# One attention unit's products ordered apart, some float32 products made bf16, and the routing work given other places

### Which function is being tuned?

```python
x = x + xattn(layernorm(x), ctx, ctx)      # 32 blocks of 128 tokens, width 128, 16 heads of 8
x = x + moe(layernorm(x))                  # 8 experts of 512, the 2 best for each token

# xattn: scores = q k^T / sqrt(8), causal mask, softmax, times v, times w_o, + b_o
# moe:   logits = x gate^T; top 2; softmax over the two
#        sum of we * ((silu(x wg^T) * (x wu^T)) wd^T)
```

### What does the change do?

- PE: the scores of unit u+1 are formed before the wait for the maxima of u; the turned scores of u stay behind it.
- The maxima and the identity that turns them are bf16. The output bias, a float32 product of 128x128 with the identity, becomes one product of bf16 rows (three bf16 parts of the bias, made once on POOL).
- `mv2` has two buffers, so the moments of the next group no longer wait for the inverse root of the present one.
- The normalised rows are written by one ACT instruction in place of two, after the unit's exp, and each of the four row buffers has its own semaphore for its scatters.
- The pieces of the routing get other units. In the expert stage three results are scattered early (at slots 7, 8, 14) where before eight were (every second slot from 4), and the buffers of weighted results are 8 in place of 4.

```diff
-YR = 4
+YR = XR                       # 8
+EARLY = 3
 def u_count(q):
-    return 8 * q + 21 if q < NQ - 1 else SLOT + 11
+    return 8 * q + 23 if q < NQ - 1 else SLOT + 11
 def u_rank(q):
-    return 8 * q + 22 if q < NQ - 1 else SLOT + 13
+    return 8 * q + 25 - q // (NQ - 2) if q < NQ - 1 else SLOT + 13
 def u_scatter(q, i):
-    return (8 * q + 25 if q < NQ - 1 else SLOT + 15) + i
+    if q == NQ - 2:
+        return SLOT + (9, 10, 12, 13)[i]
+    if q == NQ - 3:
+        return SLOT + (2, 3, 5, 5)[i]
+    return 8 * q + (27, 28, 30, 31)[i] if q < NQ - 1 else SLOT + 15 + i
+def u_result(j):
+    return SLOT + (7, 8, 14)[j]
...
-        negx = sb("negx", [P, 2, P])
+        negx = sb("negx", [P, 2, P], BF16)
-        mv2 = sb("mv2", [P, 4, 2])
+        mv2 = sb("mv2", [P, 2, 4, 2])
...
-                if u >= SLOT + 4 and (u - SLOT) % 2 == 0:
-                    j = (u - SLOT - 4) // 2
+                for j in due(u, u_result, EARLY):
                     add(j, j % XR, j % YR, 0)
...
-                pe.matmul(M1[:, PROJ:PROJ + P], identf[:], bob[:], start=True, stop=False)
+                pe.matmul(M1[:, PROJ:PROJ + P], onesb[:], bobr[:], start=True, stop=False)
...
                 aside(u)
+                if u + 1 < NU:
+                    after(pe, s_pr, u - 1)
+                    for a in range(4):
+                        for i in range(2):
+                            mask(u + 1, i, a, maskS)
+                    for g in range(HG):
+                        for i in range(2):
+                            mm = score(u + 1, i, g, False)
+                    mm.then_inc(s_sc, 1)
                 if u < NU:
                     pe.wait_ge(s_nm, u + 1)
-                    pe.transpose(M1[:, MAXT:MAXT + P], negx[:, u % 2, :], identf[:]).then_inc(s_mT, 1)
-
-                if u + 1 < NU:
-                    after(pe, s_pr, u - 1)
-                for a in range(4):
-                    for i in range(2):
-                        if u + 1 < NU:
-                            mask(u + 1, i, a, maskS)
-                        if u < NU:
+                    pe.matmul(M1[:, MAXT:MAXT + P], negx[:, u % 2, :], identb[:], start=True, stop=True).then_inc(s_mT, 1)
+                    for a in range(4):
+                        for i in range(2):
                             mask(u, i, a, maskT)
-                for g in range(HG):
-                    for i in range(2):
-                        if u + 1 < NU:
-                            mm = score(u + 1, i, g, False)
-                        if u < NU:
+                    for g in range(HG):
+                        for i in range(2):
                             score(u, i, g, True)
-                if u + 1 < NU:
-                    mm.then_inc(s_sc, 1)
-                if u < NU:
                     shift(u)
...
-                for k in range(2):
-                    ins = act.activation(rows[:, q % 2, i, k, 0:P], x[:, b, :], ACT.Identity,
-                                         scale=y2[:, i:i + 1], bias=nmr[:, i:i + 1])
+                act.activation(rows[:, q % 2, i, :, 0:P], x[:, b, :].unsqueeze(1).to_broadcast([P, 2, P]), ACT.Identity,
+                               scale=y2[:, i:i + 1], bias=nmr[:, i:i + 1]).then_inc(s_rows, 1)
...
                 dve.wait_ge(s_x2, b + 1)
-                after(dve, s_inv, q)
+                after(dve, s_inv, q - 1)
                 dve.bn_stats(st2[:, i, :], x[:, b, :]).then_inc(s_ra, 1)
```

More of the change, by code:

```diff
@@ L93, in u_tokens @@
 def u_tokens(q):
-    return 8 * q + 16 if q < NQ - 1 else SLOT + 6
+    return 8 * q + 17 if q < NQ - 1 else SLOT + 8
 def u_rows(b):
-    return 2 * b + 14 - b % 4 if b < NB - 4 else SLOT + 5 + b % 4 // 2
+    return 2 * b + 15 - b % 4 if b < NB - 4 else SLOT + 5 + b % 4 // 2 * 2
 def u_turn(b):
-    return 2 * b + 15 - b % 4 if b < NB - 4 else SLOT + 7
+    return 2 * b + 17 - b % 4 if b < NB - 4 else SLOT + 8
 def u_logits(b):
-    return 2 * b + 16 - b % 4 if b < NB - 4 else SLOT + 9
+    return 2 * b + 18 - b % 4 if b < NB - 4 else SLOT + 9
 def u_choose(q, half):
-    return 8 * q + 18 + 2 * half if q < NQ - 1 else SLOT + 10
+    return 8 * q + 20 + 2 * half if q < NQ - 1 else SLOT + 10
 def u_count(q):
-    return 8 * q + 21 if q < NQ - 1 else SLOT + 11
+    return 8 * q + 23 if q < NQ - 1 else SLOT + 11
 def u_rank(q):
-    return 8 * q + 22 if q < NQ - 1 else SLOT + 13
+    return 8 * q + 25 - q // (NQ - 2) if q < NQ - 1 else SLOT + 13
 def u_place(q):
-    return 8 * q + 24 if q < NQ - 1 else SLOT + 14
+    return 8 * q + 26 - q // (NQ - 2) if q < NQ - 1 else SLOT + 14
 def u_scatter(q, i):
-    return (8 * q + 25 if q < NQ - 1 else SLOT + 15) + i
+    if q == NQ - 2:
[5 more added lines that the diff above has]
+    return SLOT + (7, 8, 14)[j]
 def due(u, when, count):
@@ L184, in build @@
         ident4 = sb("ident4", [P, P], BF16)
+        identb = sb("identb", [P, P], BF16)
+        bobs = sb("bobs", [P, 2, P], BF16)
+        bobr = sb("bobr", [P, P], BF16)
         sel = sb("sel", [P, HG, P], BF16)
@@ L247, in build @@
         xtl = after_q[:, 5120:5120 + 2 * TW].rearrange("p (n t) -> p n t", n=2)
-        yw = after_q[:, 6144:6144 + 2 * YR * TW].bitcast(F32).rearrange("p (n h d) -> p n h d", n=YR, h=2)
+        yw = kc[:].rearrange("p g t -> p (g t)")[:, 0:2 * YR * TW].bitcast(F32).rearrange("p (n h d) -> p n h d", n=YR, h=2)
         sg = after_q[:, 8192:8192 + 2048].bitcast(F32).rearrange("p (n c) -> p n c", n=2)
@@ L274, in build @@
         done = tb1[:, 368:377]
-        yin = kc[:].rearrange("p g t -> p (g t)")[:, 0:16 * GT].bitcast(F32).rearrange(
+        yin = after_q[:, 0:16 * GT].bitcast(F32).rearrange(
             "p (n k b d) -> p n k b d", n=4, k=2, b=GB)
@@ L302, in build @@
             "lo_ready", "v_ready", "stacked_psum", "stacked_act", "stacked_dve")]
+        s_bias = sem("out_bias_rows")
         s_spare_pool, s_spare_dve = sem("spare_pool"), sem("spare_dve")
@@ L311, in build @@
             "rank_psum", "rank_copied", "position_chain", "positions_ready", "pad_tile_ready", "tok_ready")]
-        s_scat = [sem("scattered_0"), sem("scattered_1")]
+        s_scat = [[sem(f"scattered_{r}_{i}") for i in range(4)] for r in range(2)]
         (s_t1, s_tab1, s_tot, s_tab, s_padw, s_dump) = [sem(n) for n in (
@@ L358, in _ @@
             sp.wait_ge(s_tab1, 1)
-            sp.wait_ge(s_scat[0], 128 * ((QT + 1) // 2))
-            sp.wait_ge(s_scat[1], 128 * (QT // 2))
+            for i in range(4):
+                sp.wait_ge(s_scat[0][i], 32 * ((QT + 1) // 2))
+                sp.wait_ge(s_scat[1][i], 32 * (QT // 2))
             for j in range(K1):
@@ L368, in _ @@
             for r in range(2):
-                sp.wait_ge(s_scat[r], 128 * NQ // 2)
+                for i in range(4):
+                    sp.wait_ge(s_scat[r][i], 32 * NQ // 2)
             for j in range(K1, 2 * XR):
@@ L412, in _ @@
             pool.memset(pre[:], 0.0)
+            pool.memset(bobr[:], 0.0).then_inc(s_bias, 1)
             pool.memset(ebig[:], math.e)
@@ L443, in _ @@
             pool.memset(rows[:].rearrange("p r j k c -> p (r j k) c")[:, :, P + 2:RW], 0.0)
+            pool.wait_ge(s_set, 3)
+            pool.tensor_copy(bobs[:, 0, :], bob[:]).then_inc(s_bias, 1)
+            pool.wait_ge(s_bias, 2)
+            pool.tensor_tensor(bob[:], bob[:], bobs[:, 0, :], ALU.subtract).then_inc(s_bias, 1)
+            pool.wait_ge(s_bias, 3)
+            pool.tensor_copy(bobs[:, 1, :], bob[:]).then_inc(s_bias, 1)
+            pool.wait_ge(s_bias, 4)
+            pool.tensor_tensor(bob[:], bob[:], bobs[:, 1, :], ALU.subtract).then_inc(s_bias, 1)
+            pool.wait_ge(s_bias, 5)
+            pool.tensor_copy(bobr[0:1, :], bobs[0:1, 0, :]).then_inc(s_bias, 1)
+            pool.wait_ge(s_bias, 6)
+            pool.tensor_copy(bobr[32:33, :], bobs[32:33, 1, :]).then_inc(s_bias, 1)
+            pool.wait_ge(s_bias, 7)
+            pool.tensor_copy(bobr[64:65, :], bob[64:65, :]).then_inc(s_bias, 1)
             NW = 7
@@ L472, in inverse_root @@
                 pool.wait_ge(s_nw, c + 5)
-                pool.tensor_tensor(t2[:], y2[:], mv2[:, :, 0], ALU.mult).then_inc(s_nw, 1)
+                pool.tensor_tensor(t2[:], y2[:], mv2[:, q % 2, :, 0], ALU.mult).then_inc(s_nw, 1)
                 pool.wait_ge(s_nw, c + 6)
@@ L479, in tokens @@
                 ring = q % 2
-                after(pool, s_scat[ring], 128 * (q // 2))
+                for i in range(4):
+                    after(pool, s_scat[ring][i], 32 * (q // 2))
                 for k in range(2):
@@ L512, in scatter @@
                         out=slots[:, :], out_offset=bass.IndirectOffsetOnAxis(ap=posi[:, ring, k, i:i + 1], axis=0),
-                        in_=rows[:, ring, i, k, :], in_offset=None).then_inc(s_scat[ring], 16)
+                        in_=rows[:, ring, i, k, :], in_offset=None).then_inc(s_scat[ring][i], 16)
             def add(j, ring, par, earlier):
@@ L528, in _ @@
                     down_low(u // 3 - 1)
```

(37 more changed lines are left out.)

### Where does the old version spend its time?

The page is one execution under the profiler, slowest core; times in us unless marked ns, Lnnn a source line. Parts: engine busy times, 40 slices in busy tenths (PEclk is TensorE's granted clock), DMA queues, the critical chain, the costliest instruction groups (busy, mean ns, idle before and its releaser), DMA issues.

```text
span 531.9 us, 19074 instructions
## 1 busy us (share of the span) xinstructions
PE 407.3 (77%) x7130; PEld 320.9 (60%) x7131; DVE 353.8 (67%) x784; ACT 294.5 (55%) x692; POOL 258.7 (49%) x365
## 2 busy tenths in 40 slices
PE   0647767799979797979797959689789989999400
PEld 0313433577767585757575748577678878989400
DVE  4896677478777776768696655567566666666335
ACT  1224547567867474747464757336567767776300
POOL 2699950023343737373646575777244344444410
PEclk9967889699998989998899989899899999999955
DMA  9433322000000101010002201214322122220069
GB/s 265 152 99 100 117 85 105 2 4 4 4 4 9 39 14 33 14 34 19 28 20 69 63 26 53 62 62 133 87 63 57 48 60 60 60 63 32 30 193 290
DMA packets 38684, 35.40 MB, mean 67 GB/s; under 512 B 4208, under 2 KB 33776, under 8 KB 38480
## 3 DMA queue, kind: packets, MB, share of 16 engines
q1 hardware_dynamic: 31184, 19.08, 13.0%
q0 software_dynamic: 5696, 13.64, 7.7%
q10 hardware_dynamic: 1728, 1.60, 1.0%
HBM read 21.55 MB, written 12.75 MB: 64 GB/s over the span
## 4 chain that ended last, share of the span: by engine, by line
PE 31%; POOL 16%; issue 16%; DVE 14%; DMA 14%; ACT 4%; SPq 3%; ACTq 1%; DVEq 1%; POOLq 0%
DMA ys<-qc,early 9%; POOL slots L511 7%; PE M L664 5%; PE M L667 3%; POOL ys L521 3%; PE R L787 3%; PE R L634 2%; DVE rden L1122 2%; PE M L575 2%; PE R L773 2%; DMA kc<-ys 2%; DVE early L1069 2%; PE M L578 2%; PE R L642 2%; PE R L774 2%
## 5 line engine op out<-in xcount | busy, mean ns | idle before, releaser
L521 POOL DMA_INDIRECT ys<-qc,early x78 | 77.6, 994 | 83.9 <-DMA ys<-qc,early 45.4
L1115 DVE TENSOR_REDUCE negx<-R 128x8 f32<-128x1024 f32 x64 | 78.0, 1219 | 29.5 <-PE R L642 29.2
L1307 DVE TENSOR_TENSOR pr<-vz,pr 128x512 f16<-128x512 f32 x78 | 54.2, 694 | 50.0 <-ACT pr L974 49.9
L974 ACT ACTIVATE pr<-vz 128x512 f16<-128x512 f32 x78 | 49.1, 629 | 52.1 <-DVE vz L1302 50.9
L511 POOL DMA_INDIRECT slots<-rows,posi x64 | 64.5, 1007 | 23.7 <-issue 18.5
L954 ACT ACTIVATE pr<-R 128x1024 f32<-128x1024 f32 x64 | 65.9, 1029 | 13.0 <-PE R L652 11.7
L1302 DVE SCALAR_TENSOR_TENSOR vz<-R,qc 128x512 f32<-128x512 f32 x78 | 53.6, 687 | 20.7 <-ACT qc L969 11.5
L787 PE MATMUL R<-wdx,pr 128*128 x936 | 61.3, 224 | 4.0 <-DVE pr L1307 3.9
L787 PEld LDWEIGHTS R<-wdx,pr 128*128 128x128 f16 x936 | 57.2, 101 | 6.2 <-issue 5.0
L664 PE MATMUL M<-pr,vz 128*32 128x128 f32 x1024 | 56.1, 293 | 3.5 <-DVE oT L1128 1.9
L667 PE MATMUL M<-pr,oz 128*32 128x128 f32 x1024 | 54.3, 285 | 0.0
(11 more groups left out here) (197 smaller groups left out, 1026.1 us busy)
## 6 DMA issues: line engine op xcount, KB each, us to landing
early<-slots SPq DMA_DIRECT2D x39, 132.0 KB, 2.3
kc<-ys SPq DMA_DIRECT2D x16, 256.0 KB, 4.6
x<-in_x SPq DMA_DIRECT2D x4, 512.0 KB, 8.6
ctxT<-in_ctxT SPq DMA_DIRECT2D x8, 256.0 KB, 3.4
rows<-in_wgT POOLq DMA_DIRECT2D x4, 512.0 KB, 4.5
rows<-in_wuT POOLq DMA_DIRECT2D x4, 512.0 KB, 4.2
wdx<-in_wdT SPq DMA_DIRECT2D x1, 2048.0 KB, 8.3
out<-x SPq DMA_DIRECT2D x8, 256.0 KB, 4.5
```

The source lines that it names most:

```text
L521: pool.indirect_dma_start(out=ys[:, :], out_offset=bass.IndirectOffsetOnAxis(ap=xt[:, ring, h, P:P + 1].bitcast(I32), axis=0), in_=yw[:, p ...
L1115: dve.tensor_reduce(negx[:, half, 64 * half:64 * half + 64].rearrange("p (i w) -> p i w", i=2)[:, :, 0:HG], R[:, 2 * (u % 3):2 * (u % 3) + ...
L1307: dve.tensor_tensor(hidl[:, 2 * par + hf], hid[:, 2 * par + hf], hidh[:, 2 * par + hf], ALU.subtract).then_inc(s_hl, 1)
```

### How fast was the old version?

| what | value |
|---|---|
| median of 3 runs | 535.46 us (534.21 to 536.48) |
| the profiled execution | 533.74 us, span 531.9 us |
| busy in the span | PE 407.3, DVE 353.8, ACT 294.5, POOL 258.7 us |
| first product of a unit's scores to the last | 95.5 to 293.6 us |
| busy from 120 to 200 us | PE 70.6, DVE 60.5, ACT 56.4, POOL 34.8 us of 80 |
| a POOL scatter into `slots` (line 511) | 64 instructions, mean 1007 ns; 0.30 us of issue between two |
| a POOL scatter of results (line 521) | 78 instructions, mean 994 ns |
| granted clock, mean of the run | 0.907 of full speed |

### What happened to the run time?

New time over old: 1.0276, so slower.

The changed kernel takes 550.59 us (median of 4 runs, 549.45 to 551.93) against 535.97 us on the same chip: ratio 1.0276, interval 1.0234 to 1.0319. It is slower by 14.6 us.

A forecast was written before the change was run, and what follows sets the result against it. No engine was taken as full in the attention: PE and DVE wait for one another in a ring. Attention, counted at -6 us, and expert stage, -9 us, together gave -15 us: 520 us, range 507 to 533 us.

The forecast's parts named there:

- the sum of the attention: Attention, 198 us for 64 units: 26 - 15 - 23 = -12 us, counted as -6 because the waits overlap.
- 26 us for the order: PE in the attention: two halves apart, each on two groups of rows, cost some 0.4 us more a unit.
- 15 us won by bf16 products: PE in the attention: turned maxima in bf16 win an estimated 10 us, the bias product 5 us.
- 23 us won by waits that go: Attention: 13 us of PE's waits, and most of the 12 us behind the inverse root, come back.
- the 9 us that the expert stage was to win: Expert stage: PE waits three times, 13.8 us, for POOL's count before the rank; counted as -9 us.
- 4.9 us for the maxima: PE in the attention: idle time for the maxima, counted among the 13 us of PE's waits to win.
- 8.0 us for the normalised outputs: PE in the attention: idle time for `oT`, which was to come earlier; counted among PE's 13 us.
- DVE's wait for the inverse root: Attention: DVE idles 11.8 us for POOL's inverse root; this wait was to go.
- The one that was to come later by two slots: Expert stage: the rank of the group before the last comes two slots later; part of the -9 us.
- The last one, which was to go: Expert stage: POOL has 8 early indirect DMAs instead of 14, about 1.3 us each, so the last count's wait goes.
- The rival to the forecast: PE limits the attention, the order costs its full 26 us, postponed result scatters move waits to later tiles: 543 us; slower 0.09.

### Why was the prediction wrong?

The kernel got 14.6 us slower (535.97 to 550.59 us) where 15 us faster was forecast. **The main cause is PE's new order: with the old order put back alone in the changed kernel it takes 514.0 us in place of 550.6, so the order costs 36.6 us, and all the rest of the change gains 21 us.** Within the order it is above all one place: the product that turns the maxima (the turning product) now stands between two halves of 16 products each, the masks and scores of unit u+1 and the turned ones of unit u. The step that failed is the sum of the attention, "26 - 15 - 23": 26 us for the order, 15 us won by bf16 products, 23 us won by waits that go (-12 us, of which it counted 6). It had the order's cost too small, the waits that the order would bring back too large, and the clock at nothing. A second step failed as well, the 9 us that the expert stage was to win.

- *The cost of the order, forecast at about 0.4 us a unit, 26 us.* From the first of these products to the shift behind them it took 0.61 us with the old order and 1.17 us with the new one (medians on full clock): 0.56 us a unit, 36 us over 64 units. The forecast's reason was that the halves no longer run side by side on four groups of rows. With the halves written one after the other, but both behind the turning product, the chip overlapped them in part by itself: the section took 0.85 us, the attention was only 4.5 us longer than with the old order (166.3 against 161.8 us), and the kernel took 517.3 us. What costs is the turning product between them. It uses the whole array, and no product of the second half starts ahead of it. It starts 0.146 us after the last 32-row product, where those start in pairs 0.05 to 0.06 us apart, and the next 32-row product starts 0.162 us after it. With it between the halves, but the wait ahead of both, the attention took 186.7 us, 20.4 us more than with it ahead of both; 9.5 us more of half clock are in that. The Trainium skill, "TensorEngine Tiling (Array Packing)", Key Properties, says that changing the tiling mode drains the engine; the gaps of 0.146 and 0.162 us fit that. The prediction did not count these changes.

- *The waits, forecast to give 23 us back.* 13 us of them were said to be PE's: 4.9 us for the maxima and 8.0 us for the normalised outputs. The 8.0 us are idle time of the weight loads; the products themselves waited 1.9 us for these outputs, so PE had 6.8 us to win. Against the old order in the changed kernel, where PE waits 5.4 us for the maxima and 9.3 us for the outputs, the new one does save 11.9 us (0.9 and 1.9 us are left). That is 0.19 us a unit against 0.56: net 0.37 us, and four units on full clock do take 11.6 us in place of 10.0, 0.40 us each. That this net equals the 0.4 us that were forecast before the waits came off is luck. Nor was the wait's place worth anything: with the wait ahead of the scores again and nothing else moved, four units took the same 11.4 and 11.8 us. The other 10 us of the 23 were DVE's wait for the inverse root, which is treated below.

- *The clock, left out.* In both kernels the granted clock falls to half (1.2 GHz) near 95 us, as the attention begins, after 13 us in which PE was busy for 9. With the old order the full clock came back after 10.2 us; in the changed kernel only after 37.5 us, though PE was busy 36.5 of them. It fell once more, for 13.7 us, at 276 us, when PE had just stood 1.5 us for the normalised output. The kernel with only the wait put first has 31.2 us less of half clock within the attention, and its attention is 12.9 us shorter. A kernel that differs from the changed one in the expert stage alone had 16.9 us of half clock in its attention in place of 49.5, and took 185.6 us for it in place of 199.6. So of the 37.8 us that the order costs in the attention 13 to 14 go with the longer half-clock stretches, which the same program does not always show, and 24 to 25 are left. Why the half level lasted so long is open: no run holds the clock apart from the order.

- *The float32 products made bf16, forecast at 15 us.* This was about right. With the old order kept, the time from the turning product to the shift went from 0.698 to 0.610 us, 6 us over 64 units where 10 were forecast. From the bias product to the product behind the output projection it went from 0.548 to 0.343 us (medians on full clock), 7 us over 32 blocks where 5 were forecast. Neither was measured by itself.

- *What the prediction had only in part, and what saved the kernel from worse.* PE waited 19.7 us, six times, within the attention before for POOL's count ahead of the rank; the prediction looked at this wait only from 285 us on. It did have the other end of it, DVE's 11.8 us behind POOL's inverse root: the count stands right behind the inverse root on POOL, and each of the six waits of PE ends 1.5 us after one of DVE's. In the changed kernel both are gone: groups of four units with such a wait went from 14.9 to about 10 us when the old order was kept. With it the other parts of the change cut the attention from 193.6 to 161.8 us. Whether the second buffer of the moments, the new units or POOL's new sequence of pieces did it, no run tells. The order put into the kernel before by itself costs 52 us (587.5 us).

- *The expert stage, forecast at -9 us.* It lost 11.6 us. Two waits for the count had been seen there. The one that was to come later by two slots did shrink, from 5.6 to 0.4 us. The last one, which was to go because POOL has fewer scatters ahead of it, grew from 4.9 to 6.1 us. New waits came: the way to tile 0 is 5.6 us longer, since the scatters of group 4, the last that tile 0 needs, stand up to three units later. Tiles 10 to 13 take 10.0 us more, since results 3 and 4 are scattered behind the last group's eight scatters, and the loads of tiles 11 and 12, the padding stores and tile 13 queue up behind them. Each was undone alone: group 4 sooner brought the first stage back from 14.9 to 9.4 us, results 3 and 4 sooner the second from 26.1 to 16.1 us. Measured by stage, the forecast missed by more here (11.6 us lost, 9 to be won) than in the attention (6.0 lost, 6 to be won), because in the attention the waits for POOL that went covered most of the order's cost.

The rival to the forecast, 543 us by lost side-by-side products and waits moved to later tiles, named much of what happened and fell 8 us short. It had neither the clock nor the waits for POOL's count, and these two pull in opposite ways; it had been given 0.09. The waits of the kernel before had been read as time that the change would bring.

### What carries over to other kernels?

Before products are moved ahead of a wait, write down what will stand between them: a product on the whole array between two streams of 32-row products keeps them from running side by side and adds gaps on its way in and out, 0.32 us a unit here, more than the 0.19 us of idle time that the move filled. Read a wait in the row of the products, not in that of the weight loads, before it is counted as time to win. And when a busy engine gets busier and the kernel slower, count products per microsecond, not busy time. When work in an in-order queue is postponed, follow every queue behind it to its end, as here from a result's scatter by way of a tile's load and the padding to a tile two places on.

### What did the runs show of the hardware?

- Products on different groups of rows overtook each other: with eight scores on two groups ahead of eight masks on the other two in the program, the first masks started at 202.89 us, 10 ns after the first scores and ahead of the last six; all 63 units show it. The Trainium skill, "TensorE: Matmul & The Clock Gate", Step-by-step, says that only weight loads are pulled ahead and that matmuls stay in program order; the recorded starts here do not agree. The time from the turning product to the shift agrees with the starts: it is 0.24 us longer than interleaved by hand, where one half after the other would add about 0.45 us (an estimate, from the 0.619 - 0.162 = 0.457 us that the turned half takes alone in the changed kernel).
- The half-clock stretch at the start of the attention was 10.2 us long in all three profiled executions in which the turning product stood ahead of all 32 masks and scores (the kernel before, and the changed kernel with the old order or with both halves behind that product), and 13.7, 20.5, 20.5, 37.5 and 47.8 us in the five in which it stood between the halves. In one kernel of the second kind ten runs took 532.2 to 546.8 us, with mean granted clocks from 0.910 down to 0.889.
- In the kernel before, PE's six waits for the rank's count within the attention end at 160.2, 186.1, 211.6, 237.4, 262.9 and 289.2 us, and the granted clock falls to half for 3.4 us at 160.3, 187.6, 211.5, 238.8, 262.7 and 290.0 us. In the six profiled kernels with the changed routing these waits are gone, and no stretch of 3.4 us is left in the attention.
